# Decoder layer on one core: retention scores kept in eight tiles and summed in one run

**Profiler page.** One profiled execution on the slowest core, in us unless ns is written; L12 is line 12 of the kernel. 1 busy time (PEld: TensorE's weight loads), 2 busy tenths in 40 slices (PEclk: granted clock), 3 DMA queues, 4 the chain that ended last, 5 costly groups with the idle time before them and its releaser, 6 DMA issues.

```text
span 379.2 us, 8929 instructions
## 1 busy us (share of the span) xinstructions
PE 367.8 (97%) x3382; PEld 332.1 (88%) x3382; DVE 290.3 (77%) x569; ACT 220.0 (58%) x399; POOL 161.3 (43%) x137
## 2 busy tenths in 40 slices
PE   8999998999999999999999999999989999999994
PEld 7889897998999899899899989988877889989893
DVE  4686898799689879979978996898576578483745
ACT  5998579556557445564645644666555355572640
POOL 1023122755474475456547447435533092240403
PEclk9999999999999999999999999999999999999999
DMA  7747110010011011001000103100000001010011
GB/s 244 226 155 279 29 57 2 29 55 2 10 26 49 0 28 55 0 28 55 0 0 28 55 0 112 57 2 2 0 3 2 2 0 57 1 54 3 1 57 55
DMA packets 9320, 17.25 MB, mean 45 GB/s; under 512 B 1360, under 2 KB 3792, under 8 KB 8912
## 3 DMA queue, kind: packets, MB, share of 16 engines
q1 hardware_dynamic: 9296, 16.92, 13.3%
HBM read 14.82 MB, written 2.10 MB: 45 GB/s over the span
## 4 chain that ended last, share of the span: by engine, by line
PE 78%; DVE 9%; ACT 5%; POOL 4%; issue 2%; DMA 1%; POOLq 0%; SPq 0%; DVEq 0%; ACTq 0%
PE bank L489 17%; PE bank L642 11%; PE bank L649 10%; PE bank L429 7%; PE bank L574 5%; PE bank L591 4%; PE bank L386 4%; PE bank L480 3%; PE bank L347 2%; PE bank L462 2%; PE bank L443 2%; PE bank L446 2%; PE bank L444 2%; PE bank L419 1%; PE bank L582 1%
## 5 line engine op out<-in xcount | busy, mean ns | idle before, releaser
L1639 POOL TENSOR_TENSOR rr<-rvar,Half 128x24 f32<-128x24 f32 x8 | 33.4, 4171 | 20.0 <-DVE rvar L1350 20.0
L1153 ACT ACTIVATE hid<-bank,B 128x512 f32<-128x512 f32 x32 | 22.0, 687 | 30.2 <-PE bank L642 29.8
L1343 DVE TENSOR_TENSOR work_c<-bank,Mask 128x512 f32<-128x512 f32 x48 | 30.3, 684 | 8.5 <-PE bank L574 8.5
L649 PE MATMUL bank<-W2h,hidh 128*128 128x256 f32 x128 | 36.4, 284 | 0.1
L649 PE MATMUL bank<-W2h,hidl 128*128 128x256 f32 x128 | 35.9, 280 | 0.0
L649 PE MATMUL bank<-W2l,hidh 128*128 128x256 f32 x128 | 35.8, 280 | 0.0
L1195 DVE TENSOR_TENSOR hidl<-hid,hidh 128x512 fp32r<-128x512 f32 x32 | 22.6, 720 | 17.0 <-ACT hidh L1155 16.9
L642 PE MATMUL bank<-x2Th,W1h 128*128 128x512 f32 x64 | 25.8, 403 | 0.0
L912 ACT ACTIVATE x<-x1b,nmB,rsB 128x256 f32<-128x256 f32 x16 | 8.7, 593 | 29.1 <-POOL nmB L1626 29.1
L649 PEld LDWEIGHTS bank<-W2h,hidh 128*128 128x128 f32 x128 | 24.0, 188 | 1.8 <-issue 0.9
L642 PE MATMUL bank<-x2Th,W1l 128*128 128x512 f32 x64 | 25.2, 394 | 0.0
(11 more groups left out here) (242 smaller groups left out, 1321.3 us busy)
## 6 DMA issues: line engine op xcount, KB each, us to landing
work_c<-in_x_feat SPq DMA_DIRECT2D x8, 256.0 KB, 3.1
cT<-in_c_feat SPq DMA_DIRECT2D x8, 256.0 KB, 2.9
xres<-in_x_tok SPq DMA_DIRECT2D x8, 256.0 KB, 2.7
W<-in_w SPq DMA_DIRECT2D x2, 1024.0 KB, 6.1
xTp<-in_x_feat SPq DMA_DIRECT2D x7, 256.0 KB, 2.7
out_rows<-xo SPq DMA_DIRECT2D x3, 512.0 KB, 2.7
work_b<-in_rope SPq DMA_DIRECT2D x1, 1024.0 KB, 5.7
out_rows<-xo SPq DMA_DIRECT2D x4, 128.0 KB, 1.9
```

Of the source, the lines that this page charges most:

```text
L649: last = mm(down_out(n, t), h[:, f % HR, t * P:(t + 1) * P], w, start=f == 0 and m == 0 and (t % 2 == 0 or not whole), stop=f == NF - 1 an ...
L1153: activation(hid[:, f % HR, :], bank[up_bank(n, f)][:], ACT.Gelu, bias=B1[:, f:f + 1]).then_inc(s_h, 1)
L1343: v.tensor_tensor(quarters(Sb[n % RS], 4), quarters(bank[banks[n % len(banks)]][:], 4), causal_four, ALU.mult).then_inc(s_Sb, 1)
L1639: g.tensor_tensor(rr[:, 0:EARLY], rvar[:, 0:EARLY], Half[:, 0:EARLY], ALU.pow).then_inc(s_rr, 1)
```

**Starting point.**

| what | value |
|---|---|
| profiled execution: time, span | 381.07 us, 379.2 us |
| TensorE matmul busy | 367.8 us, 97% |
| VectorE busy | 290.3 us, 77% |
| ScalarE busy | 220.0 us, 58% |
| GpSimd busy | 161.3 us, 43% |
| chain that ended last, by engine | PE 78%, DVE 9%, ACT 5%, POOL 4% |
| two steps, 139.78 to 171.26 and to 203.00 us | PE busy 31.48 of 31.48 and 31.74 of 31.74 us; granted clock 1.00 |

**Computes.**

```python
q = einsum('bld,hde->bhle', query, W_Q)      # 16 heads of 16
k = einsum('bld,hde->bhle', key, W_K)
v = einsum('bld,hde->bhle', value, W_V)
q, k = _xpos(q, downscale=False), _xpos(k, downscale=True)
sim = einsum('bhnd,bhsd->bhns', q, k) * _decay_mask(L, H)[None]
ret = einsum('bhns,bhsd->bhnd', sim, v)
ret = (ret - mean(ret)) / sqrt(var(ret) + GN_EPS)
out = (ret * silu(query @ g_w.T + g_b)) @ out_w.T + out_b
x = _layernorm(x + out)                      # x2 in the kernel
```

**Change tried.**

`Sb` gets eight tiles, the second four in the rope's tiles. The rope waits until the row before is summed, and the wait of the masks on the sums goes. On TensorE the first sum is moved behind the attention's output product and joined with the second, and the transpose of x2 stands between the key and query projections. ScalarE keeps the summed retention ahead of x2. VectorE masks the second four units ahead of the layer norm's statistics.

```diff
-    RS = 4
+    RS = 8
-    Sb = [work_c[:, (7 + n) * PACK:(8 + n) * PACK] for n in range(3)] + [work_b[:, 7 * PACK:8 * PACK]]
+    Sb = [work_c[:, (7 + n) * PACK:(8 + n) * PACK] for n in range(3)] + [work_b[:, 7 * PACK:8 * PACK], kc, ks, qc, qs]
...
@@ TensorE, step
                 if b is not None:
-                    b_sum(b, UNITS[0])
                     b_scores(b, UNITS[1])
                 if a is not None:
                     a_out(a)
-                if c is not None:
-                    b_x2T(c)
-                if b is not None:
-                    b_sum(b, UNITS[1])
+                if b is not None:
+                    b_sum(b, UNITS[0] + UNITS[1])
                 if late:
                     b_k(a, 5)
                 if p is not None:
                     p_qk(p, 5, Wk2, s_kp)
+                if c is not None:
+                    b_x2T(c)
+                if p is not None:
                     p_qk(p, 6, Wq2, s_qp)
...
@@ ScalarE, step
-                if c is not None:
-                    b_x2(c)
                 if a is not None:
                     a_square(a)
                 if p is not None:
                     p_v(p)
+                if b is not None:
+                    b_retT(b)
                 if c is not None:
+                    b_x2(c)
                     b_x2T(c)
-                if b is not None:
-                    b_retT(b)
...
@@ VectorE, b_rope
+                after(dve, s_ret, NR * i)
...
@@ VectorE, b_mask
-                if n >= RS:
-                    dve.wait_ge(s_ret, NR * i + n - RS + 1)
...
@@ VectorE, step
                 if a is not None:
                     a_weights(a)
+                if b is not None:
+                    for n in UNITS[1]:
+                        b_mask(b, n)
                 if c is not None:
                     b_stats(c)
                 if b is not None:
-                    for n in UNITS[1]:
-                        b_mask(b, n)
                     b_gate2(b)
```

**Effect.** New time over old: 1.027, so slower.

The changed kernel takes 391.04 us (median of 6 runs, 390.53 to 393.01), the kernel before 381.02 us (6 runs, 380.48 to 382.0) beside it: 1.027 times the time, 95% interval 1.025 to 1.029. It is 10.0 us slower; 5.7 us were forecast.

A forecast was written before the change was run, and what follows sets the result against it. The prediction took TensorE to bound the kernel. A transpose 1.15 us later, net of the saved switch, over five loop steps gave 5.7 us more, hence 386.3 us, range 383.5 to 388.3.

The forecast's parts named there:

- TensorE sets the pace, so only its waits count: In a steady step of about 31.5 us TensorE is busy throughout; only its own work or waits reach the end.
- One switch into the 32-column form is saved, 0.1 us a step: On TensorE, one of two switches into the 32-column summing form goes: some 0.1 us a step, 0.6 us in all.
- The masks come at 158.8 and end at 161.2, the statistics start there: On VectorE, the second masks last about 2.4 us; the layer norm's statistics start behind them, 3.1 us later than 158.14.
- The copy of x2 moves to 165.0, plus 0.15 us for ScalarE's new order, and `rn`'s power waits for it; TensorE's transpose is 1.15 us later: GpSimd's in-order queue ends `rn`'s power near 167.4 instead of 165.6, delaying TensorE's attention output transpose, net of the saved switch.
- The waits of the sum and of x2 lie inside that shift, some 0.2 us each: On TensorE, the merged sum and x2's transpose may wait some 0.2 us each, inside the 1.15 us shift.
- Five steps of 1.15 us, nothing in the last pipelined step: Five loop steps lose 5.7 us; in the last step feed-forward work lies ahead of the attention output's transpose.
- The other side, 380.0 us, if `rn` stays hidden: Strongest opposite case: x2's copy on GpSimd comes early enough to hide `rn`; only saved switches remain, about 380.0 us.

**Why the prediction had the direction and missed the size.**

The change made the kernel slower by 10.0 us (381.02 to 391.04 us). The main cause is a late x2, the output of the retention's layer norm. VectorE makes its statistics only after the second four masks, and two things on TensorE then wait in each step: the transpose of x2 itself (0.66 us), and the transpose of the attention output (0.82 us), because GpSimd copies x2 before it makes the power for `rn`. With that power put ahead of the copy the kernel took 387.71 us and a step 32.70 instead of 33.53 us. With the x2 transpose also fed from other data that was ready, so that it had nothing to wait for, it took 384.30 us and a step 32.00 us, against 31.92 us before the change. TensorE's new order, the merged sum and the eight tiles were all in that kernel, so by themselves they cost no more than that difference of 0.08 us a step.

- **TensorE sets the pace, so only its waits count.** Right. The step grew by 1.61 us, and its waits of 0.2, 0.66 and 0.82 us less the 0.14 us saved give 1.54 us of that. A step of 31.5 us was a misreading: from attention scores to attention scores it takes 31.92 us; the forecast didn't use it.
- **One switch into the 32-column form is saved, 0.1 us a step.** Right: the merged run took 1.88 us, two runs took 2.02 us. The Trainium skill ("TensorEngine Tiling (Array Packing)", Key Properties) says that a change of tiling mode drains TensorE; the trace agrees in that a change costs time, 0.14 us for the one that was saved.
- **The masks come at 158.8 and end at 161.2, the statistics start there.** Right. The step of the changed kernel ran 3.40 us later than the one that the forecast was read from; with that taken off, the masks came at 158.76 and the statistics at 161.16.
- **The copy of x2 moves to 165.0, plus 0.15 us for ScalarE's new order, and `rn`'s power waits for it; TensorE's transpose is 1.15 us later.** The chain was right, its length was not: the step lost 1.61 us. This is the first step that failed: a distance was carried over from the profile before and came out longer. The sum took the distance from statistics to copy, 3.79 us, as it stood. It was 4.36 us. With the 0.15 us added for ScalarE that is 0.42 us more than the sum had, nearly all of the 0.46 us that the forecast missed in a step. GpSimd's power of `rsB`, 0.70 us before, took 1.14 us, because VectorE's gate product `gt`, which reads two SBUF tiles, now ran beside it; the aggregation took 0.49 instead of 0.37 us, and why is open. With `gt` moved away the power took 0.70 us again, and the GpSimd instruction that `gt` met instead took 0.59 instead of 0.20 us. The Trainium skill ("GPSIMD Engine Reference", Key points) says that GpSimd shares its SBUF interfaces with VectorE and contends with VectorE instructions that have two SBUF inputs; the trace agrees, with 1.14 against 0.70 us. ScalarE's retention copy, for which 0.15 us were added, ended before x2 could start and cost nothing.
- **The waits of the sum and of x2 lie inside that shift, some 0.2 us each.** The sum's wait was 0.2 us; that of x2 was 0.66 us, for x2 was late by the same 0.42 us. Both lie inside the 1.61 us, as said. But they are a loss of their own when `rn` is early: then 0.78 us a step remained.
- **Five steps of 1.15 us, nothing in the last pipelined step.** The second step that failed. From the first loop step to the last pipelined one the loss was 8.3 us, and about 1.7 us (the rest of 10.0 us) came behind. The prediction looked at the feed-forward product that lies ahead of the attention output's transpose and took it for cover. But that product stands behind the transpose of x2, for which TensorE waited 1.0 us, and it waited itself 1.1 us for ScalarE's copy of the last row's values, which is queued behind x2's. With the copy made earlier the second wait went, and one of 0.54 us came up at the next transpose; the whole took 390.61 us, which the spread of the runs does not tell from 391.04 us.
- **The other side, 380.0 us, if `rn` stays hidden.** It did not. And even with `rn` hidden the kernel took 387.71 us, for the wait for x2 stands on its own: that way out was priced 7.7 us too low.

Put beside each other: 8.3 us in the loop, against 5.7 us forecast, and 1.7 us behind it, against nothing. Of the 2.6 us missed in the loop 2.3 us are five times 0.46 us; the rest is the first loop step's, 33.82 us long, where VectorE stood still for 0.38 us between the two aggregations of the layer norm, for a reason that the profile does not show.

The order on VectorE could not simply be put back. With statistics ahead of the masks again, and x2 ahead on ScalarE, the kernel took 386.98 us: the merged sum waited for the last masks, 5.0 us over six steps. In the kernel before, the first sum stood in front of the second scores, and its 1.0 us of TensorE work gave VectorE time for the statistics between the two groups of masks (they started at 158.14 us, the second masks at 159.78 us, and these waited only 0.28 us for their scores). Moving the sum away took that time, and bought 0.14 us.

**What to carry to other kernels.**

When an engine that is always busy is reordered, ask of each in-order queue what now stands ahead of what: here a copy that nobody waited for at once held up a power that TensorE needed. A distance copied from a profile holds only while the same instructions run beside it; see which VectorE instructions with two SBUF inputs will meet a GpSimd instruction on the chain. Where a matmul run is moved, count its duration as time that it gave to another engine, 1.0 us here, before counting the switch that it saves, 0.14 us.

**What the runs showed of the hardware.**

- A GpSimd power of 128x2 took 0.70 us beside VectorE's masks, which read one operand from PSUM, or beside a VectorE reduction of one tile, and 1.14 us beside a VectorE product of two 128x512 SBUF tiles; a GpSimd product of 128x2 took 0.20 and 0.59 us. The loss of about 0.4 us moved with the VectorE instruction.
- Which of the two was longer went with which had started first. In the kernel before, GpSimd's copy of x2 (from 161.93 us) kept its 0.61 us and the VectorE product that started behind it (162.18 us) took 0.90 us. With VectorE's and ScalarE's order put back in the changed kernel the product started first (162.64 us) and took 0.68 us, and the copy (162.75 us) took 1.03 us.
- In the profiled execution of the changed kernel, waits of 1.0 and 1.1 us and the work between them, in the last pipelined step, came ahead of a fall of the granted clock to 0.50, the lower level of 1.2 GHz, seen from 273 to 276 us. With `rn`'s power ahead of the copy the same two waits were there, and the profiled execution kept a mean clock of 1.0. So these waits alone don't decide it; what does was not tested.
